# A graph attention layer on one core: every third tile's head 3 transposed by DMA

## The chip, the cores and the metric

The kernel runs on one core of a Trainium2 chip. The metric is the device time of one execution in microseconds (us); lower is better. The kernel before takes 444.44 us, the median of 3 runs that lay between 444.34 and 446.25 us.

## The reference, cut to what matters

```python
h = jnp.maximum(_layernorm(x, axis=-1), 0.0)             # x: 2048 x 256, fp32
ht = (h @ W).reshape(N, 4, 256).transpose(1, 0, 2)       # 4 heads of 256
src = jnp.einsum('hnd,hd->hn', ht, a_src)
dst = jnp.einsum('hnd,hd->hn', ht, a_dst)
e = leaky_relu(src[:, :, None] + dst[:, None, :], 0.01) + adj[None]   # adj: 2048 x 2048, fp32
att = softmax(e, axis=-1)
x = x + jnp.einsum('hij,hjd->hid', att, ht).mean(axis=0)
```

For each of the 4 heads a 2048 x 2048 matrix of weights is formed row by row and multiplied by that head's 2048 x 256 values.

## The kernel before, in words

**Stages.** In the first 60 us or so the kernel normalises x, multiplies it by W, and splits the product into a high and a low fp16 half (`ht`, two parts). Then it goes through 16 tiles of 128 rows. This main part is what the change touches.

**One tile t and one head h.** ScalarE adds the source term and applies leaky ReLU over a row of 2048 (`leaky`, line 424). VectorE adds the adjacency row and finds the row's extreme (`scores`, line 618). ScalarE takes the exponential in place and sums it (`exp`, line 432). The result `e[:, h]` holds 128 rows by 2048 columns in fp32. TensorE needs it turned (columns on the partitions) and split in two fp16 halves, high and low, in `wt[:, h]`. There is one `wt[:, h]` per head, not two, so a head's next tile may only be written when that head's weighted sum of the tile before is done (`sums_done`).

**Two ways to turn a head.** For heads 0, 1 and 2 the split comes first: `hi_rows` (ScalarE, line 448; for head 0 VectorE, line 632) writes the high half of the rows as fp16 to `rows16[:, h]`, `lo_rows` (VectorE, line 637) the low half, and SyncE's queue issues one DMA transpose for each half (`turn`, line 198), each of 128 x 2048 fp16, or 0.52 MB. For head 3 TensorE transposes the fp32 rows in 16 blocks of 128 x 128 through an identity matrix into `tp` in PSUM (`transpose_half`, line 306, two halves of 8 blocks), ScalarE writes the high fp16 half to `wt` (`hi_head`, line 440, two instructions) and VectorE the low half (`lo_head`, line 625, two instructions).

**The weighted sum.** `weighted_sum(t, h)` (line 327) is 16 column blocks times 3 products (high x high, high x low, low x high), 48 matmuls of 128 x 256. It waits until the head is turned, and until VectorE has taken the same head's sum of the tile before out of PSUM (`output`, line 657, signalled by `acc_step`).

**The order of the work** is written out by hand for each engine and every wait is explicit; each engine goes through its list in order. TensorE: sum of head 0 of tile t, the transposes of head 3 of tile t, the sums of heads 1, 2 and 3. ScalarE, in the loop for t: `leaky(t,1)`, `exp(t,0)`, `hi_head(t-1)`, `leaky(t,2)`, `exp(t,1)`, `hi_rows(t,1)`, `leaky(t,3)`, `exp(t,2)`, `hi_rows(t,2)`, `leaky(t+1,0)`, `exp(t,3)`. VectorE: `scores(t,1)`, `hi_rows(t,0)`, `lo_rows(t,0)`, `lo_head(t-1)`, `output(t-2,3)`, `scores(t,2)`, `lo_rows(t,1)`, `output(t-1,0)`, `scores(t,3)`, `lo_rows(t,2)`, `output(t-1,1)`, `scores(t+1,0)`, `invert_sums(t)`, `output(t-1,2)`. SyncE's queue: `turn(t,0)`, the store of tile t-2 (line 192), `turn(t,1)`, the load of x (line 188), `turn(t,2)`, the 1 MB load of the adjacency tile t+2 (line 184).

## Time and profile before

| what | value |
|---|---|
| median of 3 runs | 444.44 us (444.34 to 446.25) |
| profiled execution, its own time | 443.15 us |
| span in the trace | 441.4 us |
| granted TensorE clock | 1.0 (full) in all slices |
| busy: TensorE, VectorE, ScalarE | 427.3, 381.2, 378.7 us |
| weight loads of TensorE | 361.3 us |
| main queue of DMA, share of 16 engines | 85.3% |

The table is from the page of the profile. The profiled execution took 1.75 us more than its span, which is what lies around the traced instructions. Busy times are sums over the span, so they say how full an engine is, not which wait ends last. For that the chain of waits and the order of time are read. In the trace PE is TensorE, PEld its weight loads, DVE VectorE, ACT ScalarE, SPq the queue of SyncE; a number after L is a line of the kernel.

### The profile page before, as it was taken

Reading aid. Unit: us, or ns where it says so; the run is one execution under the profiler, and the core shown is the slowest. Engines: PE = TensorE matmul, PEld = TensorE weight load, DVE = VectorE, ACT = ScalarE, POOL = GpSimd, SP = SyncE. Lnnn points to the kernel's source line nnn. Section 1 sums busy time; section 2 is a strip of 40 time slices with the busy share of each in tenths; the row PEclk is TensorE's granted clock in tenths of the full one; section 3 lists DMA queues with packets and bytes.
Section 4 is the critical chain, followed back from the end, with each engine's and each line's share of the span. In section 5 each row is a group of like instructions: output and inputs, shape, how many; then the busy total and the mean of one; then the engine's idle time right before and its main releaser. Section 6 shows DMA issues by size and latency. Waiting matters only on the chain.

```text
span 441.4 us, 8608 instructions
## 1 busy us (share of the span) xinstructions
PE 427.3 (97%) x3664; PEld 361.3 (82%) x3664; DVE 381.2 (86%) x436; ACT 378.7 (86%) x311; POOL 0.7 (0%) x6
## 2 busy tenths in 40 slices
PE   8889979799999999999999999999999999999997
PEld 6544425788898989898989898989899898989896
DVE  3997489899999999898989899998999999999620
ACT  6466799899999998989898989898989999898510
POOL 0000000000000000000000000000000000000000
PEclk9999999999999999999999999999999999999999
DMA  8500749999999999999989899989998999995900
GB/s 283 219 0 3 294 136 154 276 180 217 187 223 200 233 187 217 173 228 178 223 172 215 180 221 173 227 156 237 167 214 170 205 191 193 211 192 109 208 8 14
DMA packets 209942, 80.30 MB, mean 182 GB/s; under 512 B 200800, under 2 KB 206944, under 8 KB 207216
## 3 DMA queue, kind: packets, MB, share of 16 engines
q1 hardware_dynamic: 209760, 79.74, 85.3%
q8 instruction: 29, 0.48, 0.4%
q14 instruction: 9, 0.07, 0.1%
q10 hardware_dynamic: 144, 0.01, 0.0%
HBM read 27.27 MB, written 2.13 MB: 67 GB/s over the span
## 4 chain that ended last, share of the span: by engine, by line
PE 81%; DVE 7%; ACT 6%; DMA 3%; SPq 1%; issue 1%; DVEq 0%
PE f_ps L327 70%; PE tp L306 6%; PE tp L294 4%; ACT e L432 2%; DMA wt<-in_x_dram 2%; DVE ht L590 2%; ACT e L424 1%; DMA adj_sb<-in_adj_dram 1%; ACT rows L448 1%; PE f_ps L270 1%; DVE e L618 1%; DVE rows L637 1%; DVE stats L535 1%; ACT ht L412 1%; SPq L198 1%; DVE e L574 1%
## 5 line engine op out<-in xcount | busy, mean ns | idle before, releaser
L327 PE MATMUL f_ps<-ht,wt 128*128 128x256 f16 x3072 | 338.3, 273 | 2.3 <-DVE ht L590 2.3
L327 PEld LDWEIGHTS f_ps<-ht,wt 128*128 128x128 f16 x3072 | 300.5, 98 | 37.4 <-DVE ht L590 2.6
L618 DVE CUSTOM_DVE_ANT_0 e<-e,adj_sb 128x2048 f32<-128x2048 f32 x64 | 146.1, 2283 | 5.3 <-ACT e L424 1.9
L432 ACT ACTIVATE e<-e,neg_max 128x2048 f32<-128x2048 f32 x64 | 127.5, 1992 | 1.1 <-DVE neg_max L618 1.1
L424 ACT ACTIVATE e<-dst_rows,src_col 128x2048 f32<-128x2048 f32 x64 | 127.5, 1993 | 0.6 <-DMA dst_rows<-dst_dram 0.6
L637 DVE SCALAR_TENSOR_TENSOR rows<-e,rows 128x2048 f16<-128x2048 f32 x48 | 110.0, 2291 | 16.9 <-ACT rows L448 16.4
L448 ACT ACTIVATE rows<-e 128x2048 f16<-128x2048 f32 x33 | 63.1, 1912 | 0.9
L440 ACT ACTIVATE wt<-tp 128x1024 f16<-128x1024 f32 x32 | 30.9, 1017 | 22.6 <-PE tp L306 22.6
L294 PE MATMUL tp<-adj_sb,rows 128*128 128x512 f16 x192 | 43.3, 379 | 6.0 <-DVE ht L590 5.2
L625 DVE SCALAR_TENSOR_TENSOR wt<-tp,wt 128x1024 f16<-128x1024 f32 x32 | 37.6, 1216 | 6.1 <-ACT wt L440 6.1
L294 PEld LDWEIGHTS tp<-adj_sb,rows 128*128 128x128 f16 x192 | 17.9, 98 | 30.0 <-DVE ht L590 8.6
L657 DVE SCALAR_TENSOR_TENSOR x_out<-f_ps,row_inv,x_out 128x256 f32<-128x256 f32 x64 | 30.6, 477 | 11.9 <-PE f_ps L327 11.8
L306 PE MATMUL tp<-ident,e 128*128 128x128 f32 x256 | 30.6, 273 | 0.2 <-ACT e L432 0.2
L306 PEld LDWEIGHTS tp<-ident,e 128*128 128x128 f32 x256 | 28.4, 140 | 0.6 <-ACT e L432 0.4
L412 ACT ACTIVATE ht<-tp 128x1024 f16<-128x1024 f32 x16 | 16.3, 1021 | 11.6 <-PE tp L294 11.5
L590 DVE SCALAR_TENSOR_TENSOR ht<-tp,ht 128x1024 f16<-128x1024 f32 x16 | 19.5, 1221 | 7.0 <-ACT ht L412 6.9
L632 DVE TENSOR_SCALAR rows<-e 128x2048 f16<-128x2048 f32 x15 | 18.3, 1222 | 0.0
L432 ACT ACTIVATION_READ_ACCUMULATOR e<-e,neg_max 128x1 f32 x64 | 12.1, 190 | 0.0
L338 PE MATMUL tp<-ident 128*128 128x256 f16 x66 | 9.8, 321 | 1.5 <-POOL ident L241 1.5
L535 DVE BATCH_NORM_STATS2 stats<-wt 128x6 f32<-128x256 f32 x16 | 5.7, 415 | 6.2 <-DMA wt<-in_x_dram 6.2
L338 PEld LDWEIGHTS tp<-ident 128*128 128x128 f16 x66 | 7.5, 116 | 3.3 <-POOL ident L241 1.5
L386 ACT ACTIVATE wt<-wt,shift,rstd 128x256 f32<-128x256 f32 x16 | 8.3, 587 | 0.2 <-DVE shift L553 0.2
(52 smaller groups left out, 69.1 us busy)
## 6 DMA issues: line engine op xcount, KB each, us to landing
adj_sb<-in_adj_dram SPq DMA_DIRECT2D x16, 1024.0 KB, 6.1
dst_rows<-dst_dram SPq DMA_DIRECT2D x4, 1024.0 KB, 8.0
x_out<-in_x_dram SPq DMA_DIRECT2D x16, 128.0 KB, 2.9
out_dram<-x_out SPq DMA_DIRECT2D x16, 128.0 KB, 2.5
wt<-in_x_dram SPq DMA_DIRECT2D x3, 512.0 KB, 8.1
wt<-rows SPq DMA_TRANSPOSE x96, 4.5
e<-in_L_gnn_W_dram SPq DMA_DIRECT2D x2, 512.0 KB, 5.7
rows<-in_L_gnn_a_dram SPq DMA_DIRECT2D x1, 1024.0 KB, 10.8
```

The source lines that it names most:

```text
L294: last = pe.matmul(tp[:, t % 2, BANK * b:BANK * (b + 1)], hT16(batch, y)[:, k, at:at + P], w16[:, z, k, BANK * b:BANK * (b + 1)], start=(y ...
L306: last = pe.transpose(tp[:, g % 2, b * P:(b + 1) * P], e[:, HEADS - 1, c * P:(c + 1) * P], ident[:, :])
L327: last = pe.matmul(f_ps[:, h, 0:D], weights(t, h)[:, w_part, c, :], ht[:, ht_part, c, h * D:(h + 1) * D], start=(c == 0 and w_part == ht_p ...
L424: nc.scalar.activation(e[:, h, :], dst_rows[:, h, :], ACT.Prelu, bias=src_col[:, HEADS * t + h:HEADS * t + h + 1], alpha=SLOPE).then_inc(l ...
L432: nc.scalar.activation(e[:, h, :], e[:, h, :], ACT.Exp, bias=neg_max[:, h:h + 1], scale=-1.0, accum_out=row_sum[:, t % 2, h:h + 1]).then_i ...
L440: nc.scalar.activation(half_head(t, 0, half), tp[:, g % 2, :], ACT.Copy, scale=W_SCALE).then_inc(hi_of_group, 1)
L448: nc.scalar.activation(rows16[:, h, 0], e[:, h, :], ACT.Copy, scale=W_SCALE).then_inc(hi_of_rows[h], 1)
L590: nc.vector.scalar_tensor_tensor(ht[:, 1, t, :], tp[:, t % 2, :], HT_SCALE, ht[:, 0, t, :], ALU.mult, ALU.subtract).then_inc(lo_of_group, 1)
L618: nc.vector.tensor_tensor_reduce(e[:, h, :], e[:, h, :], adj_sb[:, t % 2, :], -1.0, FLT_MAX, ALU.add, ALU.min, neg_max[:, h:h + 1]).then_i ...
L625: nc.vector.scalar_tensor_tensor(half_head(t, 1, half), tp[:, g % 2, :], W_SCALE, half_head(t, 0, half), ALU.mult, ALU.subtract).then_inc( ...
L637: nc.vector.scalar_tensor_tensor(rows16[:, h, 1], e[:, h, :], W_SCALE, rows16[:, h, 0], ALU.mult, ALU.subtract).then_inc(lo_of_rows[h], 1)
L657: nc.vector.scalar_tensor_tensor(x_out[:, u, :], f_ps[:, h, 0:D], row_inv[:, u, h:h + 1], x_out[:, u, :], ALU.mult, ALU.add).then_inc(acc_ ...
```

## The change

A function `by_rows(t, h)` says which heads are split in rows and turned by DMA: heads 0 to 2 always, and head 3 in the tiles 2, 5, 8, 11 and 14. In those five tiles TensorE's 16 transposes, `hi_head` and `lo_head` are left out, and `hi_rows(t,3)` (ScalarE), `lo_rows(t,3)` (VectorE) and `turn(t,3)` (two DMA transposes) take their place. The three places of `rows16` no longer belong to a head each: all heads so split, in order of tile and head, take places 0, 1, 2, 0, 1, 2, ... in turn (`slot`), and `turn_count` is the number of uses of the place so far, which the semaphores count. `rows16` does not grow. The new `turn(t,3)` stands in SyncE's list behind the adjacency load of iteration t and ahead of `turn(t+1,0)`. `hi_rows(t,3)` stands right behind `exp(t,3)`, ahead of `leaky(t+1,1)`; `lo_rows(t,3)` stands ahead of `scores(t+1,1)` and of head 0's rows. The other eleven tiles keep their order.

```diff
@@ -33,7 +33,7 @@
     TILES = N // P
     KC = F // P
     HALF = TILES // 2
-    TURNED = 3
+    ROW_SLOTS = 3
     NH = HEADS * TILES
     BANK = 512
     LB = 4
@@ -42,6 +42,19 @@
     TURN_INC = 2 * 16
     assert HEADS == 4 and KC == 2 and D == F and N == 2048
 
+    def by_rows(t, h):
+
+        return h < HEADS - 1 or t % 3 == 2
+
+    row_heads = [(t, h) for t in range(TILES) for h in range(HEADS) if by_rows(t, h)]
+
+    def slot(t, h):
+        return row_heads.index((t, h)) % ROW_SLOTS
+
+    def turn_count(t, h):
+
+        return row_heads.index((t, h)) // ROW_SLOTS + 1
+
     ctx = ExitStack()
     with ctx:
         def sb(name, shape, dt):
@@ -56,7 +69,7 @@
         adj_sb = sb("adj_sb", [P, 2, N], F32)
         e = sb("e", [P, HEADS, N], F32)
         wt = sb("wt", [P, HEADS, 2, TILES, P], F16)
-        rows16 = sb("rows16", [P, TURNED, 2, N], F16)
+        rows16 = sb("rows16", [P, ROW_SLOTS, 2, N], F16)
         neg_max = sb("neg_max", [P, HEADS], F32)
         row_sum = sb("row_sum", [P, 2, HEADS], F32)
         row_inv = sb("row_inv", [P, 2, HEADS], F32)
@@ -138,7 +151,7 @@
         hi_of_group = sem("hi_of_group")
         lo_of_group = sem("lo_of_group")
         hi_of_rows, lo_of_rows, turned = [
-            [sem(f"{what}{h}") for h in range(TURNED)] for what in ("hi_of_rows", "lo_of_rows", "turned")]
+            [sem(f"{what}{u}") for u in range(ROW_SLOTS)] for what in ("hi_of_rows", "lo_of_rows", "turned")]
         sums_done = sem("sums_done")
         size_ready = sem("size_ready")
         size_spread = sem("size_spread")
@@ -165,7 +178,7 @@
 
         def group(t, half):
 
-            return TILES + 2 * t + half
+            return TILES + 2 * sum(not by_rows(s, HEADS - 1) for s in range(t)) + half
 
         def half_head(t, part, half):
             return weights(t, HEADS - 1)[:, part, HALF * half:HALF * (half + 1)].rearrange("p c i -> p (c i)")
@@ -194,8 +207,9 @@
             def turn(t, h):
                 wait(sp, sums_done, heads_before(t - 1, h) + 1)
                 for part, halves in enumerate((hi_of_rows, lo_of_rows)):
-                    sp.wait_ge(halves[h], t + 1)
-                    sp.dma_start_transpose(weights(t, h)[:, part], rows16[:, h, part]).then_inc(turned[h], 16)
+                    sp.wait_ge(halves[slot(t, h)], turn_count(t, h))
+                    sp.dma_start_transpose(weights(t, h)[:, part], rows16[:, slot(t, h), part]).then_inc(
+                        turned[slot(t, h)], 16)
 
             for tiles in (slice(0, 1), slice(1, LB)):
                 sp.dma_start(x_sb[:, tiles, :], x_t[:, tiles, :]).then_inc(x_batch_in[0] if tiles.start else x_first_in, 16)
@@ -217,6 +231,8 @@
             for h in range(HEADS):
                 sp.dma_start(dst_rows[:, h, :], dst_dram[h:h + 1, :].to_broadcast([P, N])).then_inc(dst_spread[h], 16)
             for t in range(TILES):
+                if t > 0 and by_rows(t - 1, HEADS - 1):
+                    turn(t - 1, HEADS - 1)
                 turn(t, 0)
                 if t >= 2:
                     store(t - 2)
@@ -229,6 +245,8 @@
                 turn(t, 2)
                 if t + 2 < TILES:
                     load_adj(t + 2)
+            if by_rows(TILES - 1, HEADS - 1):
+                turn(TILES - 1, HEADS - 1)
             store(TILES - 2)
             store(TILES - 1)
             for u in range(2):
@@ -316,12 +334,12 @@
                     pe.wait_ge(src_ready, 1)
                 else:
                     pe.wait_ge(acc_step, heads_before(t - 1, h) + 1)
-                if h < TURNED:
-                    pe.wait_ge(turned[h], TURN_INC * (t + 1))
+                if by_rows(t, h):
+                    pe.wait_ge(turned[slot(t, h)], TURN_INC * turn_count(t, h))
                 for c in range(TILES):
                     if t == 0 and h == 0:
                         pe.wait_ge(lo_of_group, c + 1)
-                    if h == HEADS - 1 and c % HALF == 0:
+                    if not by_rows(t, h) and c % HALF == 0:
                         pe.wait_ge(lo_of_group, group(t, c // HALF) + 1)
                     for w_part, ht_part in ((0, 0), (0, 1), (1, 0)):
                         last = pe.matmul(f_ps[:, h, 0:D], weights(t, h)[:, w_part, c, :],
@@ -369,7 +387,8 @@
             weighted_sum(0, 3)
             for t in range(1, TILES):
                 weighted_sum(t, 0)
-                transpose_head(t)
+                if not by_rows(t, HEADS - 1):
+                    transpose_head(t)
                 for h in range(1, HEADS):
                     weighted_sum(t, h)
 
@@ -417,8 +436,8 @@
                     if h == 0:
                         act.wait_ge(src_ready, 1)
                         act.wait_ge(w_split, 1)
-                elif h < TURNED:
-                    act.wait_ge(lo_of_rows[h], t)
+                elif by_rows(t - 1, h):
+                    act.wait_ge(lo_of_rows[slot(t - 1, h)], turn_count(t - 1, h))
                 else:
                     act.wait_ge(group_in_tp, group(t, 0))
                 nc.scalar.activation(e[:, h, :], dst_rows[:, h, :], ACT.Prelu,
@@ -442,10 +461,11 @@
 
             def hi_rows(t, h):
                 act.wait_ge(exp_done, HEADS * t + h + 1)
-                wait(act, turned[h], TURN_INC * t)
+                wait(act, turned[slot(t, h)], TURN_INC * (turn_count(t, h) - 1))
                 if t == 0 and h == 2:
                     act.wait_ge(group_in_tp, TILES)
-                nc.scalar.activation(rows16[:, h, 0], e[:, h, :], ACT.Copy, scale=W_SCALE).then_inc(hi_of_rows[h], 1)
+                nc.scalar.activation(rows16[:, slot(t, h), 0], e[:, h, :], ACT.Copy, scale=W_SCALE).then_inc(
+                    hi_of_rows[slot(t, h)], 1)
 
             act.dma_start(a_part[:, :], a.rearrange("h d o -> (h d o)").rearrange("(p q) -> p q", p=P)).then_inc(
                 a_part_in, 16)
@@ -499,11 +519,14 @@
             leaky(1, 0)
             exp(0, 3)
             for t in range(1, TILES):
+                if by_rows(t - 1, HEADS - 1):
+                    hi_rows(t - 1, HEADS - 1)
                 leaky(t, 1)
                 exp(t, 0)
                 if t == 1:
                     leaky(t, 2)
-                hi_head(t - 1)
+                if not by_rows(t - 1, HEADS - 1):
+                    hi_head(t - 1)
                 if t > 1:
                     leaky(t, 2)
                 exp(t, 1)
@@ -514,7 +537,10 @@
                 if t + 1 < TILES:
                     leaky(t + 1, 0)
                 exp(t, 3)
-            hi_head(TILES - 1)
+            if by_rows(TILES - 1, HEADS - 1):
+                hi_rows(TILES - 1, HEADS - 1)
+            else:
+                hi_head(TILES - 1)
 
         @block.vector
         def _(dve):
@@ -628,14 +654,15 @@
 
             def hi_rows(t, h):
                 dve.wait_ge(exp_done, HEADS * t + h + 1)
-                wait(dve, turned[h], TURN_INC * t)
-                nc.vector.tensor_scalar(rows16[:, h, 0], e[:, h, :], W_SCALE, None, ALU.mult).then_inc(
-                    hi_of_rows[h], 1)
+                wait(dve, turned[slot(t, h)], TURN_INC * (turn_count(t, h) - 1))
+                nc.vector.tensor_scalar(rows16[:, slot(t, h), 0], e[:, h, :], W_SCALE, None, ALU.mult).then_inc(
+                    hi_of_rows[slot(t, h)], 1)
 
             def lo_rows(t, h):
-                dve.wait_ge(hi_of_rows[h], t + 1)
-                nc.vector.scalar_tensor_tensor(rows16[:, h, 1], e[:, h, :], W_SCALE, rows16[:, h, 0], ALU.mult,
-                                               ALU.subtract).then_inc(lo_of_rows[h], 1)
+                u = slot(t, h)
+                dve.wait_ge(hi_of_rows[u], turn_count(t, h))
+                nc.vector.scalar_tensor_tensor(rows16[:, u, 1], e[:, h, :], W_SCALE, rows16[:, u, 0], ALU.mult,
+                                               ALU.subtract).then_inc(lo_of_rows[u], 1)
 
             def invert_sums(t):
                 u = t % 2
@@ -701,10 +728,13 @@
             scores(1, 0)
             invert_sums(0)
             for t in range(1, TILES):
+                if by_rows(t - 1, HEADS - 1):
+                    lo_rows(t - 1, HEADS - 1)
                 scores(t, 1)
                 hi_rows(t, 0)
                 lo_rows(t, 0)
-                lo_head(t - 1)
+                if not by_rows(t - 1, HEADS - 1):
+                    lo_head(t - 1)
                 if t > 1:
                     output(t - 2, 3)
                 scores(t, 2)
@@ -718,7 +748,10 @@
                 invert_sums(t)
                 output(t - 1, 2)
             output(TILES - 2, 3)
-            lo_head(TILES - 1)
+            if by_rows(TILES - 1, HEADS - 1):
+                lo_rows(TILES - 1, HEADS - 1)
+            else:
+                lo_head(TILES - 1)
             for h in range(HEADS):
                 output(TILES - 1, h)
```

## Rows read from the trace of the kernel before

**Rows 1.** The page, busy us (share of the span) and instructions of each engine.
```profile
PE 427.3 (97%) x3664; PEld 361.3 (82%) x3664; DVE 381.2 (86%) x436; ACT 378.7 (86%) x311; POOL 0.7 (0%) x6
```
**Rows 2.** The chain that ended last, in order of time: start us, us, what.
```profile
102.94 1.97 PE tp L306 x16
104.90 20.96 PE f_ps L327 x192
125.86 1.75 PE tp L306 x16
127.61 20.96 PE f_ps L327 x192
...
262.10 1.75 PE tp L306 x16
...
421.05 1.75 PE tp L306 x16
422.80 15.73 PE f_ps L327 x144
```
**Rows 3.** Stretches: us; busy PE, PEld, DVE, ACT, POOL; clock; DMA share; GB/s.
```profile
284.81:307.51 22.70, 22.70 (x210) 20.52 (x209) 21.09 (x21) 21.27 (x16) 0.00 (x0) 1.00 0.97 200
307.51:330.22 22.71, 22.71 (x211) 20.55 (x209) 21.10 (x21) 21.27 (x16) 0.00 (x0) 1.00 0.99 200
```
**Rows 4.** Groups of instructions from 150 to 400 us: busy us, mean ns, idle before.
```profile
L327 PE MATMUL f_ps<-ht,wt 128*128 128x256 f16 x2113 | 232.6, 273 | 0.0
...
L637 DVE SCALAR_TENSOR_TENSOR rows<-e,rows 128x2048 f16<-128x2048 f32 x34 | 77.9, 2292 | 15.0 <-ACT rows L448 14.6
L448 ACT ACTIVATE rows<-e 128x2048 f16<-128x2048 f32 x22 | 42.0, 1911 | 0.7
L625 DVE SCALAR_TENSOR_TENSOR wt<-tp,wt 128x1024 f16<-128x1024 f32 x22 | 25.8, 1216 | 0.0
L440 ACT ACTIVATE wt<-tp 128x1024 f16<-128x1024 f32 x23 | 22.3, 1021 | 15.5 <-PE tp L306 15.5
```
**Rows 5.** The timeline around the transposes of tile 8: start us, us, engine, what.
```profile
254.01 4.43 SPq L198 DMA_TRANSPOSE wt<-rows  x2
...
258.49 1.30 SPq L184 DMA_DIRECT2D adj_sb<-in_adj_dram  x1
...
263.07 1.94 ACT L440 ACTIVATE wt<-tp 128x1024 f16<-128x1024 f32 x2 [1.38 <-PE tp L306]
...
263.26 5.58 SPq L198 DMA_TRANSPOSE wt<-rows  x2
```
**Rows 6.** The timeline around the transposes of tile 2, same columns.
```profile
120.78 4.76 SPq L198 DMA_TRANSPOSE wt<-rows  x2
122.02 1.99 ACT L432 ACTIVATE e<-e,neg_max 128x2048 f32<-128x2048 f32 x1
...
125.42 0.48 DVE L657 SCALAR_TENSOR_TENSOR x_out<-f_ps,row_inv,x_out 128x256 f32<-128x256 f32 x1
125.58 0.82 SPq L184 DMA_DIRECT2D adj_sb<-in_adj_dram  x1
...
126.03 2.29 DVE L618 CUSTOM_DVE_ANT_0 e<-e,adj_sb 128x2048 f32<-128x2048 f32 x1
...
128.24 1.22 DVE L632 TENSOR_SCALAR rows<-e 128x2048 f16<-128x2048 f32 x1
```
**Rows 7.** Stretches of 1 us around tile 2's transposes, columns as in rows 3.
```profile
126.00:127.00 1.00, 1.00 (x11) 1.00 (x10) 0.97 (x1) 1.00 (x1) 0.00 (x0) 1.00 1.14 211
127.00:128.00 1.00, 1.00 (x12) 0.93 (x11) 1.00 (x1) 1.00 (x3) 0.00 (x0) 1.00 1.08 168
...
129.00:130.00 1.00, 1.00 (x12) 0.90 (x10) 0.97 (x2) 1.00 (x2) 0.00 (x0) 1.00 1.03 426
130.00:131.00 1.00, 1.00 (x12) 0.90 (x10) 1.00 (x1) 1.00 (x1) 0.00 (x0) 1.00 0.56 170
```
**Rows 8.** A stretch of 1 us and one of 7 us with one pair of DMA transposes, same columns.
```profile
293.00:294.00 1.00, 1.00 (x11) 0.90 (x10) 0.51 (x3) 1.00 (x2) 0.00 (x0) 1.00 0.00 0
...
294.00:301.00 7.00, 7.00 (x66) 6.28 (x65) 6.07 (x5) 6.97 (x5) 0.00 (x0) 1.00 0.97 170
```
**Rows 9.** The DMA transposes of line 198, from issue to landing.
```profile
DMA to landing us min/median/max: 4.3/4.5/7.3
```

## The prediction, made before the changed kernel ran

> **What bounds the kernel now.** I read the page's busy times first: TensorE 427.3 us (97%), VectorE 381.2, ScalarE 378.7 [rows 1]. Three engines are full enough to be the bound, so the share settles nothing. The chain of waits in order of time does. From 102.94 us to the end it runs through TensorE alone: 16 transposes, 192 matmuls, 16 transposes, and so on, with no wait between [rows 2]. From 102.94 to 421.05 us there are 14 such periods of 22.71 us (22.92 the first), each 20.96 us of weighted sums and 1.75 us of transposes. The reader is to see that adjacent pieces touch: start plus length of one is the start of the next. The groups say the same: the 2113 matmuls of line 327 between 150 and 400 us had 0.0 us of idle time before them [rows 4]. The granted clock is 1.00 in the stretches, the upper of the two levels, 2.4 GHz [rows 3].
>
> Next, how near the others are. ScalarE waits once in a settled period, 1.38 us ahead of `hi_head`, for TensorE's transposes [rows 5]; the group adds this up to 15.5 us over 250 us, 11 periods, or 1.41 us each [rows 4]. So ScalarE can do a tile in 22.71 - 1.38 = 21.33 us. VectorE waits for `hi_rows`, 14.6 us over the same 11 periods [rows 4], 1.33 us each, so it can do one in 21.38 us. Both are held at 22.71 us by TensorE and both are only 1.4 us from being the bound.
>
> In the trace a matmul is reported at 273 ns [rows 4], but 192 take 20.96 us [rows 2], 109 ns each: they overlap. The same holds for the 16 transposes, which cost 1.75 us, 109 ns each.
>
> The Trainium skill (Perfetto Trace Analysis, Identifying the Most-Contended Engine) says that busy time of matmuls is a bad measure of TensorE, and that the share of weight loads should be taken. By it TensorE is 20.52 / 22.70 = 90% full [rows 3] and something else might be the bound, in which case the change would bring nothing. The chain contradicts that here: no other engine stands in it. I give that reading its share in the third rival.
>
> **TensorE's part of the change.** In tiles 2, 5, 8, 11 and 14 the 16 transposes go: 5 x 1.75 = 8.75 us [rows 2]. Nothing is added on TensorE; `weighted_sum(t,3)` waits for a DMA in place of VectorE. All of it lies on the path, if the rest keeps up. Bounds: 8.75 us, and nothing if each piece that goes is replaced by an equal wait.
>
> **ScalarE and VectorE.** ScalarE loses two `hi_head` instructions and gains one `hi_rows`: 1.94 us for the pair against 1.91 us [rows 4, 5], even. VectorE loses 2.35 us (two of 1216 ns, overlapping a little) and gains one `lo_rows` of 2.29 us [rows 4], even. So their periods stay at 21.33 and 21.38 us. TensorE's period in such a tile is now 20.96 us, which is 0.4 us less than theirs. But over three tiles TensorE needs 2 x 22.71 + 20.96 = 66.38 us and the others 64.0 and 64.1 us. ScalarE also loses its wait for the transposes in such a tile, so it carries over: from one `hi_head` to the one two tiles on TensorE takes 43.67 us and ScalarE 42.66, so it waits again there, 1.0 us. The 0.4 us is covered as long as each sum has at least that much slack, and it has several us (below).
>
> The placing moves two things. `lo_rows(t,3)` now stands ahead of `scores(t+1,1)` and of head 0's rows, so those are later by 2.29 us; the `lo_head` that stood behind them is gone, so from `output(t-1,3)` on VectorE is as before. `hi_rows(t,3)` delays `leaky(t+1,1)` and `exp(t+1,0)` by 1.9 us, and what follows them on ScalarE is earlier by up to the lost wait.
>
> **Is head 3 turned in time?** This is the step that decides. Tile 2 is the tightest, since ScalarE and VectorE have not caught up: its `turn(2,2)` is issued 125.86 - 120.78 = 5.1 us ahead of the end of the head 0 sum [rows 2, 6], in tile 8 the same is 262.10 - 254.01 = 8.1 us [rows 2, 5]. I follow tile 2. `exp(2,3)` starts at 122.02 and takes 1.99 us and about 0.1 for its sum; `hi_rows(2,3)` then runs to 126.0. VectorE is free from 125.42 + 0.48 = 125.9, so `lo_rows(2,3)` runs 126.1 to 128.4. SyncE's queue issues the adjacency load at 125.58 to 126.4, then the high half until 128.6 (a pair holds the queue 4.76 us, 2.2 and more each), then the low half. A DMA transpose lands 4.5 us after its issue when it is not held up [rows 9], which would be 133.1.
>
> It is held up: the DMA engines are still at 211 GB/s of `turn(2,2)` to about 127.6, then come the 1.05 MB of adjacency at 426 GB/s, done at about 130.6 [rows 7]. Then 1.05 MB of transposes at 211 GB/s, 5.0 us: 135.6, and 0.3 us to the signal. TensorE wants head 3 at 125.86 + 2 x 5.24 = 136.3 (a sum is 20.96 / 4 = 5.24 us, and no transposes come in between). Slack 0.4 us.
>
> Next in line is `turn(3,0)`. The rows come from `scores(3,1)` 128.4 to 130.7, `hi_rows` to 131.9, `lo_rows` to 134.2 (before, `hi_rows` began at 128.24 [rows 6]). DMA is free at 135.6 and done at 140.6, signalled at 140.9. TensorE wants it at 136.3 + 5.24 = 141.6. Slack 0.7 us. A pair may cost more than its bytes: the 7 us stretch with one pair in it is busy 0.97 [rows 8], 6.8 us as its upper end. At 6.8 us the two pairs would be done at 137.7 and 144.5, a loss of 1.4 and then 1.5 more, 2.9 us in all. I take the value by bytes, since the 211 GB/s is held in full stretches, and put 0.3 us on tile 2 (between 0 and 2.9).
>
> In the tiles 5, 8, 11 and 14 the start is 3 us better. With T the end of the head 0 sum: adjacency issued at T - 3.6 [rows 5], done near T + 2.2, pair done at T + 7.5 with its signal, wanted at T + 10.5: slack 3 us. At 6.8 us a pair it still fits (T + 9.3), and head 0 of the next tile would be done at T + 16.1 against T + 15.7. So 0 us there, at worst 0.4 each.
>
> The other waits: `turn(t,3)` needs the sum of head 3 of the tile before, done at T - 5.2, before the issue. `rows16`'s places: the user three places earlier was turned two heads ago, and its transposes land before the next user's `hi_rows` in each case, the nearest being place 0 of `turn(2,3)`, done at 135.9, against `hi_rows(3,2)` after 138 us. SyncE's queue holds 4 pairs of 4.8 us and 2.5 us of plain issues in such a tile, 21.7 us, which fits in 22.71 but leaves little. The store of tile t-2 waits behind `turn(t,0)`, 2.4 us later, and nobody waits for it soon.
>
> The sum: 443.15 - 8.75 + 0.3 = 434.7 us for a profiled execution (span 433.0). That execution was 1.3 us below the median of the runs, so the median should be 436.0 us, 1.9% faster.
>
> **Rivals.** (1) ScalarE or VectorE becomes the bound in the row tiles. Their 21.33 to 21.38 us leave 1.38 us of gain each, 5 x 1.38 = 6.9 us: 437.5 us. With one or two late DMAs of 1 to 2 us on top, up to 440.5. For it: both are within 1.4 us of the bound. Against it: the sums have 5 us and more of slack to lend, and two tiles in three give time back.
>
> (2) The slower side: the DMA engines saturate. The share is 0.97 and 0.99 in a settled tile [rows 3], 22.2 us of work by this count. One more pair is 6.8 us by the same count [rows 8]. Three tiles would then be 3 x 22.2 + 6.8 = 73.4 us against 68.1 now, 5.3 us more, five times: 444.4 + 26 = 471 us. It decides from the point at which the work of three tiles passes 66.4 us. Against it: between pairs a stretch of 1 us has share 0.00 [rows 8] while the tile's share is still 0.97, and the share goes above 1 [rows 7], so it counts waiting packets. By bytes a tile is 3 x 5.0 us of transposes, 2.5 of adjacency and 0.7 of x and output, 18.2 us; three tiles and a pair 59.6 us, under 66.4. The same page of the Trainium skill (same section) calls the occupancy of the 16 DMA engines misleading, which is on the trace's side.
>
> (3) No change: `turn(t,3)` lands late by just what the transposes cost, or TensorE is not what sets the period. The former needs the pair to land at T + 12.2, 4.7 us later than worked out. 444.4 us.
>
> **Chances.** The forecast 0.64, its own range 434.5 to 438; rival 1 with late DMAs 0.21; rival 2 0.07; rival 3 0.08. From no change one can tell 0.5%, 2.2 us: faster is below 442.2. Faster 0.85, no change 0.08, slower 0.07. The range is 434.3 to 440.8 us; it reaches rival 1's end and leaves rivals 2 and 3 out.
>
> **What would show it.** Right: in the chain, after `weighted_sum(t,0)` of tiles 2, 5, 8, 11 and 14 the matmuls run on without transposes, pieces of 384 matmuls at 109 ns each; the distance between transposes is 22.71 us and 43.67 us by turns; ScalarE still waits about 1 us ahead of `hi_head`. DMA share in those tiles above 1 at 240 GB/s or so. Wrong: idle time of TensorE at line 327, released by a DMA on `wt` (the pair was late, tile 2 first), by `output` (VectorE), or ahead of the transposes by `exp` (ScalarE); or a longer landing than 4.5 us for all transposes, which would be the second rival.

## The result and the profile after

The changed kernel takes 442.46 us, the median of 5 runs (441.38 to 442.77). The kernel before took 444.44 us beside it (5 runs), and 444.9 us over the 63 runs that were made of it beside all the kernels here (443.0 to 446.9). The ratio is 0.9945, with a 95% interval of 0.9919 to 0.9970. So the change is faster, by 2 us where 8.4 were forecast; it just misses the 442.2 us from which the prediction would have called it so, and lies above the range of 434.3 to 440.8 us. Medians here are over all runs of a kernel, ratios only over those within 1.5% of its fastest run, which matters for the two kernels whose runs scatter most, `adj_pool` and `adj_act`.

The page of the changed kernel, busy time and share of the span; then the main DMA queue (packets, MB, share of 16 engines) and the transposes' median time to landing:

```profile
PE 421.0 (96%) x3584; PEld 352.9 (80%) x3584; DVE 380.7 (86%) x431; ACT 378.8 (86%) x306; POOL 0.7 (0%) x6
...
q1 hardware_dynamic: 230560, 84.98, 94.4%
...
wt<-rows SPq DMA_TRANSPOSE x106, 4.9
```

TensorE has 6.3 us less to do than in [rows 1] (8.75 us of transposes gone, some of the rest at half clock, below). The main queue is up from 85.3% to 94.4%.

The chain that ended last, in order of time (start us, us, what), against [rows 2]:

```profile
104.95 1.75 PE tp L324 x16
106.70 42.04 PE f_ps L345 x384
148.74 1.75 PE tp L324 x16
...
173.19 26.21 PE f_ps L345 x240
199.40 0.87 SPq L211
200.27 0.04 issue
200.31 5.06 DMA wt<-rows
205.38 0.14 issue
205.51 10.69 PE f_ps L345 x96
...
240.65 26.21 PE f_ps L345 x240
266.86 1.36 SPq L211
268.23 0.04 issue
268.27 5.35 DMA wt<-rows
273.62 0.14 issue
273.76 10.64 PE f_ps L345 x96
...
420.53 1.75 PE tp L324 x16
```

The transposes of tile 2 are gone, and 384 matmuls run on from 106.70 as forecast. But in tiles 5 and 8 the chain leaves TensorE: five sums from 173.19, then SyncE's queue and a DMA on `wt` (beside which TensorE does a sixth sum, head 2, and then waits), then the sum of head 3. Here is the lost gain. TensorE's starts in time show six such gaps: 0.1 us in tile 2, 1.1 in tile 5, 1.8 in tile 8, 1.5 in tile 11, 1.5 and 0.4 in tile 12, together 6.4 us. From the first to the last transposes shown the kernel before took 421.05 - 102.94 = 318.1 us, this one 420.53 - 104.95 = 315.6 us: 8.75 - 6.4 = 2.3 us gained, and 0.2 us of a wait at tile 1 that is gone.

The start of the main part is 2.0 us later than in the profiled execution of before (104.95 against 102.94). Of this 0.5 us is in the first loads; the other 1.5 us go with a fall of the clock. Columns as in [rows 3]:

```profile
78.00:82.00 4.00, 1.92 (x14) 1.57 (x15) 2.36 (x3) 4.00 (x4) 0.00 (x0) 0.90 1.03 296
82.00:86.00 4.00, 4.00 (x26) 3.12 (x25) 3.97 (x5) 2.83 (x4) 0.00 (x0) 0.67 1.11 223
```

The clock fell to 0.5, the lower level of 1.2 GHz, for 3.4 us from 81.2 us, after TensorE had waited 2.3 us for VectorE; 0.67 is the mean of the second stretch. The same fall stands in the profiles of thirteen of the fifteen experiments below, also where no row tile was made (`slots_only`), so it is not the change's. The profiled execution of before lacks it, though TensorE waited the same 2.3 us there; what decides is not shown.

SyncE's queue over a row tile and the two tiles behind it, in order of time:

```profile
193.93 1.12 SPq L197 DMA_DIRECT2D adj_sb<-in_adj_dram  x1
195.15 12.46 SPq L211 DMA_TRANSPOSE wt<-rows  x4
207.65 1.25 SPq L205 DMA_DIRECT2D out_dram<-x_out  x1
209.00 4.79 SPq L211 DMA_TRANSPOSE wt<-rows  x2
...
214.68 5.91 SPq L211 DMA_TRANSPOSE wt<-rows  x2
220.63 0.58 SPq L197 DMA_DIRECT2D adj_sb<-in_adj_dram  x1
221.31 7.22 SPq L211 DMA_TRANSPOSE wt<-rows  x2
...
235.88 5.16 SPq L211 DMA_TRANSPOSE wt<-rows  x2
241.09 0.81 SPq L197 DMA_DIRECT2D adj_sb<-in_adj_dram  x1
242.00 7.59 SPq L211 DMA_TRANSPOSE wt<-rows  x2
```

Except where lines are left out, each starts 0.1 us or less behind the end of the one above: the queue hardly ever waits for work. Summed over the timeline it is issuing 65.2 of the 67 us from 193 to 260, where it was 48.5 before. And each pair right behind an adjacency load is long: 7.2 and 7.6 us in place of 4.8. Taken singly, the first transpose behind the load at 193.93 is held 5.12 us. In [rows 5] the queue had idle time of 3.5 us between that load and the next pair, and the pair took 5.6 us.

What the DMA engines did meanwhile, the same columns:

```profile
197.00:198.00 1.00, 1.00 (x11) 0.90 (x10) 0.97 (x2) 1.00 (x2) 0.00 (x0) 1.00 0.95 401
201.00:202.00 1.00, 1.00 (x12) 0.90 (x10) 1.00 (x1) 1.00 (x2) 0.00 (x0) 1.00 1.18 254
202.00:203.00 1.00, 1.00 (x12) 0.90 (x10) 1.00 (x3) 1.00 (x1) 0.00 (x0) 1.00 1.92 61
```

The adjacency comes in at 401 GB/s, then a burst of transposes at 254, then a hole at 61 GB/s between transposes. A sum by bytes at each kind's full rate leaves such holes out. The median time of a transpose to its landing rose from 4.5 us [rows 9] to 4.9 us, the sign that the prediction had named for its second rival.

### The profile page after: what moved, and what is told of

It is laid out like the page before. It is cut to its first block, busy times and chain, and to the rows that moved or that the text cites. A ratio compares the mean times of both kernels' runs of the same rounds, so it can differ in the third digit from the quotient of the medians.

```text
span 440.7 us, 8443 instructions
## 1 busy us (share of the span) xinstructions
PE 421.0 (96%) x3584; PEld 352.9 (80%) x3584; DVE 380.7 (86%) x431; ACT 378.8 (86%) x306; POOL 0.7 (0%) x6
## 3 DMA queue, kind: packets, MB, share of 16 engines
q1 hardware_dynamic: 230560, 84.98, 94.4%
## 4 chain that ended last, share of the span: by engine, by line
PE 80%; DMA 7%; DVE 6%; ACT 5%; SPq 1%; issue 0%
PE f_ps L345 71%; DMA wt<-rows 5%; PE tp L324 4%; PE tp L312 4%; DMA wt<-in_x_dram 2%; ACT ht L431 2%; ACT e L451 1%; ACT e L443 1%; PE f_ps L288 1%; DVE ht L616 1%; DVE stats L561 1%; SPq L211 1%; ACT rows L467 1%; DVE e L600 1%; DVE e L644 1%; DVE adj_sb L592 1%
## 5 line engine op out<-in xcount | busy, mean ns | idle before, releaser
L664 DVE SCALAR_TENSOR_TENSOR rows<-e,rows 128x2048 f16<-128x2048 f32 x53 | 121.4, 2291 | 16.4 <-ACT rows L467 15.6
L467 ACT ACTIVATE rows<-e 128x2048 f16<-128x2048 f32 x38 | 72.6, 1912 | 2.7 <-DMA wt<-rows 1.4
L312 PEld LDWEIGHTS tp<-adj_sb,rows 128*128 128x128 f16 x192 | 17.9, 98 | 30.0 <-DVE ht L616 8.7
L459 ACT ACTIVATE wt<-tp 128x1024 f16<-128x1024 f32 x22 | 21.3, 1018 | 19.7 <-PE tp L324 19.7
L651 DVE SCALAR_TENSOR_TENSOR wt<-tp,wt 128x1024 f16<-128x1024 f32 x22 | 25.9, 1217 | 6.5 <-ACT wt L459 6.5
L431 ACT ACTIVATE ht<-tp 128x1024 f16<-128x1024 f32 x16 | 16.3, 1021 | 11.7 <-PE tp L312 11.5
L324 PE MATMUL tp<-ident,e 128*128 128x128 f32 x176 | 21.0, 273 | 0.0
L324 PEld LDWEIGHTS tp<-ident,e 128*128 128x128 f32 x176 | 19.6, 140 | 0.1
## 6 DMA issues: line engine op xcount, KB each, us to landing
rows<-in_L_gnn_a_dram SPq DMA_DIRECT2D x1, 1024.0 KB, 11.4
```

Of the source, the lines that this page charges most:

```text
L312: last = pe.matmul(tp[:, t % 2, BANK * b:BANK * (b + 1)], hT16(batch, y)[:, k, at:at + P], w16[:, z, k, BANK * b:BANK * (b + 1)], start=(y ...
L324: last = pe.transpose(tp[:, g % 2, b * P:(b + 1) * P], e[:, HEADS - 1, c * P:(c + 1) * P], ident[:, :])
L431: nc.scalar.activation(ht[:, 0, t, :], tp[:, t % 2, :], ACT.Copy, scale=HT_SCALE).then_inc(hi_of_group, 1)
L467: nc.scalar.activation(rows16[:, slot(t, h), 0], e[:, h, :], ACT.Copy, scale=W_SCALE).then_inc(hi_of_rows[slot(t, h)], 1)
L651: nc.vector.scalar_tensor_tensor(half_head(t, 1, half), tp[:, g % 2, :], W_SCALE, half_head(t, 0, half), ALU.mult, ALU.subtract).then_inc( ...
L664: nc.vector.scalar_tensor_tensor(rows16[:, u, 1], e[:, h, :], W_SCALE, rows16[:, u, 0], ALU.mult, ALU.subtract).then_inc(lo_of_rows[u], 1)
```

## The experiments

Three theories at first. Queue: SyncE's list has no idle time, mostly since a transpose behind a 1 MB load is held 3 us; take the load off the queue and the gain comes. Data: the 16 DMA engines are full, whoever issues. Position: head 3's pair is late because it stands directly behind the load. The later expectations call it the total theory that the queue's work in three tiles, all holds included, fills the time, whatever the order.

**Only the places in turn.**
```diff
-        return h < HEADS - 1 or t % 3 == 2
+        return h < HEADS - 1 or False
```


> The changed kernel with no row tile: the three places are counted as in the change, but head 3 is turned by TensorE in all 16 tiles. The order of every queue is that of the kernel before. Queue theory (the extra pair of DMA transposes fills SyncE's queue) and data theory (it fills the DMA engines): both expect 444.4 us, no change, and idle time of SyncE's queue as before (about 18 us in 67). Rival: the start-up lost 2 us in the changed kernel (first period at 104.95 us in place of 102.94, with the granted clock at 0.5 for 3.4 us). If that comes from the program's text or layout it is here too (446 us, a dip of the clock); if it is chance, it comes and goes between runs.

445.14 us, ratio 0.9999 (0.9962 to 1.0036). The places cost and bring nothing. The clock fell at the same point (3.4 us from 80.2 us).

**The adjacency loads on GpSimd's queue.**
```diff
-                if t + 2 < TILES:
-                    load_adj(t + 2)
...
+            for t in range(1, TILES):
+                if t > 1:
+                    pool.wait_ge(max_done, HEADS * (t - 1))
+                nc.gpsimd.dma_start(adj_sb[:, t % 2, :], adj[bass.ts(t, P), :]).then_inc(adj_sw[t % 2], 16)
```


> The changed kernel with the 1 MB adjacency loads of tiles 1 to 15 issued by GpSimd on its own queue, with their own semaphores. Queue theory: SyncE's list loses 0.8 us of issue and the 3 us for which the transpose behind each load is held (5.1 to 6.1 us in place of 2.3); it has idle time again, head 3 is in time, and the 6.4 us of waits of TensorE ahead of line 345 go: 442.5 - 6.4 = 436 us. Data theory: the same bytes go over the same 16 DMA engines, so nothing changes: 442 us, the same waits. A third: the GpSimd queue's loads and the transposes mix in time, the transposes slow down: over 444 us.

469.32 us over runs of 462.1 to 475.8, ratio 1.044 (1.036 to 1.051), the third expectation. Its trace, that of the longest run: the last transpose of tile 0 in the queue's timeline; a stretch of 8 us in it, columns as above; and the time of all transposes to their landing:

```profile
82.92 17.04 SPq L212 DMA_TRANSPOSE wt<-rows  x1
...
90.00:98.00 8.00, 6.03 (x47) 5.01 (x45) 6.10 (x6) 5.21 (x6) 0.00 (x0) 0.88 1.40 60
...
DMA to landing us min/median/max: 4.2/5.1/22.8
```

One transpose for each load is held: three of the fifteen for 12.3 to 17.0 us, the others for 4.7 to 7.4 us. In the worst case the engines together move 60 GB/s for 8 us, their share above 1. In one queue the load goes first and the transposes wait for 3 us; from two queues they mix, and at times both crawl. The queue theory's way out is worse than the illness, and with TensorE's idle gaps the clock falls to half four times from 81 us on, for 3.4 to 10 us.

**The same loads on ScalarE's queue, and GpSimd's in the kernel before.** In `adj_act` ScalarE issues the load behind `exp(t,3)`:
```diff
                 exp(t, 3)
+                if t + 2 < TILES:
+                    act.dma_start(adj_sb[:, t % 2, :], adj[bass.ts(t + 2, P), :]).then_inc(adj_in[t % 2], 16)
```


> The changed kernel with the adjacency loads of tiles 2 to 15 issued on ScalarE's queue, right behind exp of head 3. Queue theory, each queue held by its own outstanding descriptors: as with GpSimd's queue, 436 us, less what the issue costs ScalarE (14 issues of up to 1 us, mostly covered by its 1 us of idle time). Shared-generator theory (ScalarE's and SyncE's queues are fed by the same thing that is held by a 1 MB load): transposes behind it still take 5 us, 442 us or, if ScalarE is held too, slower. Data theory: 442 us.

455.96 us over runs of 445.7 to 466.1, ratio 1.008 (0.9999 to 1.016), so slower than the change and not told apart from the kernel before; in the profile, that of the longest run, a transpose is held up to 11.7 us, and TensorE waits 21 us for them. `before_adj_pool` is the kernel before with GpSimd's loads as above.

> The kernel before (head 3 on TensorE in all tiles) with the same adjacency loads on GpSimd's queue. Its period is set by TensorE, SyncE's queue has 18 us of idle time in 67: both theories expect no change, 444.4 us. If this one is faster or slower by over 1 us, the gain of the same edit in the changed kernel is not only that of the queue.

455.85 us, ratio 1.023 (1.019 to 1.027), against an expectation of no change. Its runs agree (453.7 to 456.2), one transpose is held 12.4 us, and TensorE waits once, 7.0 us, for a pair at 97 us. So the mixing costs also where the queue has idle time, and neither of these two could tell queue from data. I changed the question: less work, or the same work in another order.

**The extra pair's data taken away.**
```diff
+                    if h == HEADS - 1:
+                        sp.dma_start_transpose(weights(t, h)[:, part, 0:1], rows16[:, slot(t, h), part, 0:P]).then_inc(
+                            turned[slot(t, h)], 16)
```


> The changed kernel, but the two DMA transposes of head 3 in the five row tiles carry 128 of the 2048 columns, so fifteen sixteenths of head 3's weights in those tiles are left out. All else (hi_rows, lo_rows, the order, the waits, no transposes on TensorE) stays. If the DMA work of the extra pair is what ate the gain: TensorE's waits at line 345 go, 5 x 1.75 = 8.75 us under the kernel before, 436.4 us against 445.1. If ScalarE or VectorE became the bound (rival 1 of the prediction): waits of TensorE stay and it ends at 438 or above. If the wait is in neither: 442.5 us, as the change.

435.39 us, ratio 0.9789 (0.9758 to 0.9819).

```profile
L349 PE MATMUL f_ps<-ht,wt 128*128 128x256 f16 x3072 | 339.2, 273 | 2.3 <-DVE ht L620 2.3
```

The group of the weighted sums (busy us, mean ns, idle before it) has no idle time but the 2.3 us of the start. The 8.75 us are all there. ScalarE and VectorE keep up, so rival 1 of the prediction falls and the working of those two engines stands.

**The adjacency loads taken away.**
```diff
-                if t + 2 < TILES:
-                    load_adj(t + 2)
...
-                    dve.wait_ge(adj_in[t % 2], 16 * (t // 2 + 1))
+                    dve.wait_ge(adj_in[t % 2], 16)
```


> The changed kernel without the adjacency loads of tiles 2 to 15 (the scores of these tiles read the first two tiles' adjacency again, so their part of the computation is left out). The ten extra full transposes stay. If it is the sum of DMA work, or the adjacency load ahead of head 3's pair, that makes head 3 late: 436.4 us and SyncE's queue idle for over 10 us in 67. If the transposes by themselves fill the queue (20 of 2.3 to 2.5 us and the plain issues are only 55 in 66 us, so not expected): 441 us or more.

437.06 us, ratio 0.9809 (0.9780 to 0.9838), no wait of TensorE. Ten more full transposes are carried in time when 15 MB of loads are not there. Either is carried in time alone; both together are too much. These two show that it is DMA work, and not ScalarE or VectorE, that makes head 3 late; sum or position they leave open.

**The load moved away from the pair.**
```diff
                     store(t - 2)
+                    if t + 1 < TILES:
+                        load_adj(t + 1)
                 turn(t, 1)
...
-                if t + 2 < TILES:
-                    load_adj(t + 2)
+                if t == 0:
+                    load_adj(2)
```


> The changed kernel with the adjacency load moved in SyncE's list: no longer directly ahead of turn(t,3) or turn(t+1,0), but behind the store of tile t-2, ahead of turn(t,1). Same transfers, same queue. Position theory (head 3's pair is late because it stands directly behind the 1 MB load and is held 3 us): the waits for head 3 shrink from 1.0 to 1.8 us to nothing, the sum 3 us less for tiles 5, 8 and 11 and up to 2 more behind them, 438 to 440 us. Total theory (SyncE's queue has no idle time left, 65 to 66 us of work in 67): the period of three tiles stays 67.2 us or more, the waits only move to another head, 442 us. Slower, 445 us or more, if the adjacency now comes late for the scores.

449.78 us, ratio 1.010 (1.007 to 1.013): slower than the change and than the kernel before, the third expectation. Waits by who waited for whom (us in total, times, longest):

```profile
DVE e L646 <- DMA adj_sb<-in_adj_dram: 18.0, 8, 4.9
...
PE f_ps L347 <- DMA wt<-rows: 10.3, 10, 2.0
```

The adjacency does come late for the scores: the load now stands behind `turn(t+1,0)` and a store, and VectorE waits for it eight times, 18.0 us, where in the change it waits once, 1.6 us. ScalarE waits 16.0 us for VectorE in turn, and the rows to be transposed are late with them. TensorE's ten waits for transposes are partly this. The transpose behind the load is held 6.0 us in the mean (5.1 to 8.0) against 5.3 in the change. As two things changed at once, this run decides nothing between position and total.

**Fewer row tiles.**
```diff
-        return h < HEADS - 1 or t % 3 == 2
+        return h < HEADS - 1 or t % 5 == 4
```


> Row tiles 4, 9 and 14 in place of 2, 5, 8, 11 and 14. Total theory: in five tiles there are 110.1 us for TensorE and about 12 x 4.8 + 3 pairs' share less of queue work than before, so SyncE's queue has idle time left and all of 3 x 1.75 = 5.25 us is kept: 445.1 - 5.3 = 439.9 us, faster than the changed kernel with five. Position theory: each row tile still loses 1 to 1.8 us to the held pair, 3 x 0.4 = 1.2 us gained: 444 us.

439.95 us, ratio 0.9883 (0.9860 to 0.9906): three row tiles gain 5.2 us by the ratio, five gained 2.4. (The expectation's 110.1 us for five tiles was mis-stated; it is 111.8, one row tile in five.) Here the load of the row tile 4 is still in front of head 3's pair, held 5.3 us, and TensorE waits for nothing but one time 0.3 us. So position alone costs nothing, as long as the queue recovers.

**Four row tiles** (2, 6, 10, 14): `t % 4 == 2`.

> Row tiles 2, 6, 10 and 14 in place of 2, 5, 8, 11 and 14. By the total theory the queue of SyncE needs for four tiles with one extra pair 66 us (three tiles and a pair, as in the changed kernel) plus one tile of 3 pairs at 4.9 us, 2.5 us of plain issues and 3 us of holding, 20 us: 86 us, under TensorE's 4 x 22.71 - 1.75 = 89.1 us. So all of 4 x 1.75 = 7.0 us is kept: 444.9 - 7.0 = 437.9 us. If each row tile loses 0.5 us or more by its own position: 440 us or more.

439.64 us, ratio 0.9883 (0.9856 to 0.9909). Of 7.0 us 5.2 were kept by the ratio; TensorE waited 0.7 us for transposes in the profile. Most of what is missing lies in the start, which differs between executions. From the first transpose of tile 1 to the end, the profiled executions took 338.4 us before and in `slots_only`, 335.9 in the change, 333.5 with three row tiles, 332.3 with four, and 329.5 in both `small_turn3` and `no_adj`. So in its main part this kernel keeps 6.1 of the 7.0 us.

**x and output for three tiles at once,** the same bytes in 6 loads and 6 stores in place of 16 and 16; `x_out` grows for it, and `stats` of the start moves into `dst_rows` to make room:
```diff
-                sp.dma_start(x_out[:, t % 2, :], x[bass.ts(t, P), :]).then_inc(x_in[t % 2], 16)
+                u, n = G * (k % 2), min(G, TILES - G * k)
+                sp.dma_start(x_out[:, u:u + n, :], x_t[:, G * k:G * k + n, :]).then_inc(x_in[k % 2], 16)
...
-                if t >= 2:
-                    store(t - 2)
+                if t in (4, 7, 10, 13):
+                    store(t - 2, G)
```


> The changed kernel (five row tiles) with the loads of x and the stores of the output made for three tiles at once: 6 and 6 in place of 16 and 16, the same bytes. Queue theory, the total decides: four plain issues less in three tiles, 0.6 to 1.3 us each, and the transposes behind them not slowed: 63 us or less of 66.4, head 3 in time, 436.4 to 438 us. Position theory, the pair of head 3 is late because it stands behind the adjacency load: 442 us, unchanged. Data theory by bytes: 442 us, unchanged.

439.07 us over runs of 437.4 to 441.8, ratio 0.9871 (0.9837 to 0.9904): 3.4 us less than the change with the same bytes. TensorE's waits on DMA fell from 5.5 to 3.8 us by the list of waits, in an execution of 441.7 us, near the longest. This speaks against a limit by bytes alone. But it did not open idle time in the queue, as the queue theory wanted: it still issues 66.3 of 68 us. Its transposes, but for those directly behind an adjacency load, now take 2.57 us each in the mean against 2.47. Time taken from plain issues went in part into longer transposes, as it would if something behind the queue pushed it back.

**Each transpose in two.**
```diff
+                    for c in (0, HALF):
+                        sp.dma_start_transpose(weights(t, h)[:, part, c:c + HALF],
+                                               rows16[:, slot(t, h), part, c * P:(c + HALF) * P]).then_inc(
+                                                   turned[slot(t, h)], 16)
```


> The changed kernel with each DMA transpose of 128 x 2048 issued as two of 128 x 1024: the same bytes, twice the instructions. If the 2.3 us for which a transpose holds SyncE's queue goes with the bytes: 442.5 us, each issue 1.2 us. If it goes with the instruction: the queue would need 20 x 2.3 = 46 us more in three tiles, over 550 us. Between them, a fixed part of 0.1 us each: 2 us more in three tiles, 450 us.

461.86 us, ratio 1.038 (1.035 to 1.041). How long a transpose holds the queue (ns, shortest, median and longest), first in this kernel, then in the change:

```profile
L212 SPq DMA_TRANSPOSE wt<-rows x212: 1231/1336/4260, 62.4 to 442.5; - x106
```
```profile
L211 SPq DMA_TRANSPOSE wt<-rows x106: 1380/2376/6129, 61.2 to 419.8; - x106
```

In the mean a half takes 1.56 us and a whole one 2.80, or 1.40 for each half of it: 0.16 us more, where I had put 0.1 between the two. But 162 of the 212 halves take 1.23 to 1.36 us, the shortest whole transpose of the kernel before took 1.32 us, and in `small_turn3` most of those of 128 columns took 1.11 to 1.13. So there is a floor of 1.1 to 1.3 us for each instruction that hardly depends on its bytes, and what a transpose takes above it reads as time for which it is held. And the half directly behind an adjacency load is mostly not held (1.24 us); the next one is, for 4 us in most cases. So the hold isn't tied to the place directly behind the load; it reads as if it set in once a certain amount is under way, which is argued, not shown.

**Seven row tiles** (2, 4, ..., 14), with x by three.

> The kernel with x and output for three tiles at once, and row tiles 2, 4, 6, 8, 10, 12 and 14. TensorE needs 22.71 + 20.96 = 43.67 us for two tiles; ScalarE and VectorE 42.7; SyncE's queue 7 pairs at 4.9 us, two adjacency loads with 3.8 us each and 1 us of others, 42.9 us. If all three hold: 444.9 - 12.25 = 432.6 us. If the queue needs a little more than worked out, 5% more is 45 us for two tiles, 1.4 us of waits in each pair of tiles: 442 us. I expect 436 to 440 us.

445.57 us, ratio 1.002 (0.999 to 1.005), out of the expected 436 to 440 us: 12.25 us of transposes removed from TensorE, and nothing gained.

The rates from 150 to 350 us, columns as in [rows 3]. First the kernel before, then the change, then seven row tiles:

```profile
150.00:350.00 200.00, 200.00 (x1834) 180.72 (x1833) 186.59 (x178) 188.42 (x142) 0.00 (x0) 1.00 1.00 200
```
```profile
150.00:350.00 200.00, 194.78 (x1781) 174.53 (x1780) 188.47 (x178) 190.41 (x142) 0.00 (x0) 1.00 1.10 214
```
```profile
150.00:350.00 200.00, 191.28 (x1717) 169.85 (x1716) 182.13 (x168) 182.57 (x135) 0.00 (x0) 0.98 1.12 217
```

The last figure is the reading: 200, 214, 217 GB/s. With more to carry the rate stops at 214 to 217, and TensorE's busy time falls from 200.0 to 194.8 and 191.3 us of 200. In the same stretch no packet was in flight for 11.3 us before, 1.4 us in the change and 0.5 us with seven row tiles. This mixture of transposes and loads has a ceiling, and the change goes up to it. It isn't one of bytes alone: `adj_early` and `split_turns` move the change's bytes, with no packet in flight for only about 1 us of the 200, at 206 and 199 GB/s.

What was open then was place or sum, and whether the grouped transfers gain through the queue. Three more runs.

**The load one place later in row tiles,** behind `turn(t,3)`:
```diff
                     turn(t - 1, HEADS - 1)
+                if 1 <= t < TILES - 1:
+                    load_adj(t + 1)
                 turn(t, 0)
```


> The changed kernel with the adjacency load one place later in SyncE's list: behind turn(t,3) in row tiles, ahead of turn(t+1,0) as before. Only in row tiles is the list another one. Position theory: head 3's pair is no longer held 3 us, its slack grows by 3 us, and head 0's pair behind the load has 5 us more time than head 3's had: the waits of 1.05, 1.83 and 1.48 us at head 3 go, 438 to 439 us. Total theory: the sum of the queue's work for three tiles is the same 67 us, the waits turn up at head 0 or 2 of the next tile, 441 to 443 us.

444.68 us over runs of 442.6 to 447.5, ratio 0.9996 (0.9972 to 1.0019): worse than the change and out of both expectations on the high side. Its chain:

```profile
241.03 31.45 PE f_ps L345 x288
272.49 3.53 SPq L211
276.01 0.04 issue
276.06 4.34 DMA wt<-rows
280.40 0.14 issue
280.53 5.40 PE f_ps L345 x48
```

From the transposes of tile 7 on TensorE does seven sums without a gap, the seventh (head 3 of tile 8) beside the queue's piece of the chain, where in the change it stopped after six. Then head 0 of tile 9 is late by 3.0 us, and that of tile 12 by 3.1. The wait moved to the next pair, as the total theory has it; that it costs 1.2 us more there I had not worked out.

**The kernel before with x by three.**

> The kernel before, head 3 on TensorE in every tile, with x and output for three tiles at once. TensorE sets its period and SyncE's queue has 18 us of idle time in 67, so by the queue theory there is nothing to gain: 444.9 us, within 1 us. If it gains 2 us or more, the gain of the grouped transfers in the changed kernel is not the queue's.

444.88 us, ratio 1.0000 (0.9978 to 1.0022). No gain where the queue and the engines have idle time. So the 3.4 us above come neither from the placing of `stats` and `x_out`, which this kernel shares, nor from anything else that helps at all times; whether they are gained in the queue or behind it, this run can't tell.

**Both ways of making room:** x by three, row tiles 2, 6, 10 and 14.

> x and output for three tiles at once, row tiles 2, 6, 10 and 14. Total theory: the queue needs 63 to 65 us for three tiles and a pair and 19 us for the fourth tile, under 89.1 us, with more room than either edit alone: no waits of TensorE, 444.9 - 7.0 = 437.9 us, within 0.5 us the best that four row tiles can give. If the grouped x transfers themselves are what gained 3 us elsewhere (not in the queue): 436 us or less.

439.91 us, ratio 0.9865 (0.9834 to 0.9895), the lowest ratio of the kernels that compute the whole; by the ratio 439.0 us. TensorE waits once, 0.5 us, the main part of the profiled execution takes 332.0 us, and in 67 us (from 150 to 350 us) the queue has 2 to 9 us, mostly 7 to 9, in which it issues nothing, where `x_by_three` has 1.5 to 2.2. It doesn't differ from three row tiles beyond the intervals. Each of the four (three row tiles, four, x by three, both) is faster than the kernel before by 1.2 to 1.35% and than the changed one by 0.6 to 0.8% of the medians.

## Why the prediction was wrong

The bound, TensorE, was read rightly, and so was the worth of the transposes: `small_turn3` gained 9.4 us by the ratio (8.1 to 10.8) for the 8.75 us worked out. ScalarE's and VectorE's share was right as well. That `rows16`'s places in turn cost nothing was right (`slots_only`). The direction was right. The size failed at the step "Is head 3 turned in time?", in two terms.

**The work of SyncE's queue.** I put 4 pairs of 4.8 us and 2.5 us of plain issues, 21.7 us for a row tile, and by the same terms 16.9 for a plain one: 55.5 us for three. Measured from one `turn(t,0)` to the next, tiles 6 to 8 with head 3 of tile 8 took the queue 66.9 us (17.9, 20.7 and 28.3). Three transposes behind the adjacency loads took 16.4 us where I had 7.2: 9.2 of the missing 11.4 us. The nine plain issues took 8.9 us, not 7.5, and the gaps of 0.1 us between issues add up to 1.8 us. The other 17 transposes were no slower than forecast, 2.34 us against 2.4. The hold stood in the trace of before: the longest transpose, 5.1 us, was the one issued directly behind an adjacency load, in tile 0. Everywhere else the queue's idle time hid it [rows 5]. I counted the queue's time in a state with idle time and used it for one without.

**The DMA rate.** Rival 2 was dismissed with 59.6 us by bytes, each kind at its full rate. But the trace's own average was 200 GB/s [rows 3], and for 1.5 us of a settled period, 6%, no packet was in flight (1 us of it stands in [rows 8]), so the mixture ran at 200 / 0.94 = 213 GB/s when it ran. Three tiles and a pair are 200 x 68.12 + 1,049 = 14,670 KB; at 213 GB/s that is 68.9 us, not 59.6, and more than the 66.4 us that TensorE leaves. The three cycles from the transposes of tile 3 on took 67.5, 68.2 and 69.2 us. That sum was to be had from the trace of before. That it comes out so near is in part luck, since other kernels here moved the same bytes over one queue at 199 to 216 GB/s.

With the two, rows in time: head 3's pair of tile 8 was to land 7.5 us after T, the end of the head 0 sum, and landed at 273.62 - (266.86 - 5.24) = T + 12.0 us; in tile 5 at T + 11.2. The adjacency load in front of it was issued at T - 0.25 (261.37 us), not T - 3.6, since the queue had no slack left: 3.35 us. The rest, 1.2 us, lies between the load's issue and the pair's landing. TensorE wanted it at T + 10.5.

In tile 2, the tightest by my working, TensorE waited 0.1 us, where 0.3 were forecast. It did not tell for the later ones, where I took the queue to have caught up. It fell behind.

**The rivals.** Rival 3's condition, a pair at T + 12.2, was nearly met in tile 8 (T + 12.0) and about half way in tile 5 (T + 11.2, where TensorE wanted it at T + 10.5); I gave it 0.08. Rival 2 looked in the right place, since the sum of DMA work is the cause (`three_tiles` and `adj_behind` speak against the position), but its price (6.8 us a pair from the share, 471 us) was far too high: the share goes over 1 and is no occupancy. The Trainium skill's sentence that the occupancy of 16 engines misleads (Perfetto Trace Analysis, Identifying the Most-Contended Engine) agrees with the shares of 1.00, 1.10 and 1.12 above. But I used it to dismiss the rival, where the GB/s in the next column would have kept it alive. Rival 1 fell.

What stays open: what sets the ceiling, the making of the transfers behind SyncE's queue or the DMA engines. The queue's own instructions don't fill it: at their floor, 20 transposes of 1.32 us, 9 plain issues of 0.58 us and the gaps of 1.8 us would be 33 us of the 67, an estimate from the shortest ones seen. The rest reads as time for which it is held by what lies behind it. Fewer plain transfers with the same bytes helped and split transposes hurt, which points to a price per instruction or per change of kind beside the bytes. No run here parts the two, since a second queue for the loads slows the transposes by itself. A second queue for transposes wasn't tried.

## What to carry to other kernels

Where work goes from an engine to DMA, take the queue's and the engines' rate from stretches in which they are never idle, and compare bytes per period with that rate, before any latency is worked out. A queue that is 70% busy hides holds that come out at 100%. And take such a change by degrees: three row tiles in sixteen gained twice what five did, and seven, even with x and output grouped, nothing.

## What the runs showed of the hardware that I had not expected

In the change, from tile 2 on, a DMA transpose of 0.52 MB issued directly behind a 1 MB load on the same full queue holds the queue 5.0 to 6.1 us, against 2.3 to 2.5 us otherwise; cut in two, it is the second half that is held. By itself such an instruction takes 1.1 to 1.3 us of the queue, whether it carries 128, 1024 or 2048 columns. On different queues a load and a transpose in flight together at worst moved 60 GB/s for 8 us, where either alone moves 210 to 400, and one transpose took 22.8 us to land. A steady mixture on one queue reached 214 to 217 GB/s, though transposes alone ran at 254 GB/s in bursts. TensorE's clock fell to half for 3.4 us near the same place of the start in most profiled executions, at a cost of about 1.5 us, and fell again in the slower kernels, in which TensorE has longer idle gaps.
